# Evacuating projections from two engines, and moving one head's projections out of the normalisation stage, in a pre-norm transformer layer

## The chip, the cores and the metric

One Trainium2 chip, all 8 cores. Each core runs the same program on its own share of the work. The metric is the device time in microseconds of the slowest core.

## The reference

The kernel computes one pre-norm layer: causal attention with 16 heads of 128, then a gated feed-forward network whose weights are 8-bit integers with a zero point of 128. The input is 4 sequences of 2048 tokens by 2048 features.

```python
x = x + attn(layernorm(x), Wqkv, bqkv, Wo, bo)
x = x + ffn(layernorm(x), gate_w, gate_scale, up_w, up_scale, down_w, down_scale)

# attn: kqv = x @ Wqkv + bqkv, split into q, k, v of 16 heads of 128
scores = einsum('bsnh,btnh->bnst', k, q) / sqrt(128)   # the upper triangle is kept, -10000 below it
attn = softmax(scores, axis=2)
out = einsum('bnkq,bknh->bqnh', attn, v).reshape(b, s, 2048) @ Wo + bo

# ffn, W = (w - 128) * scale
y = einsum('bsi,hi->bsh', silu(x @ Wg.T) * (x @ Wu.T), Wd)
```

## The kernel before, in words

Two cores share a sequence. Each normalises all 2048 rows of the sequence (needed for K and V) and its own 1024 rows again (for Q), computes all 16 heads for its own 8 query tiles of 128 rows, and then the output projection and the feed-forward network for those rows.

The program is written as one list of instructions for each engine (class `Plan`). Each engine runs its list strictly in order; `p.wait` puts a semaphore wait into one list. So the order in which Python emits the work is the order on each engine.

**Start.** GpSimd loads small constants one after another, then issues the weights of head 0 (`emit_wqkv_dma(0)`, converted to bf16 on the way), then, after the wait `wqkv_extra[1] = [bcast_st]`, the weights of head 1, and then `wo_bf`, one large transfer that converts the whole output projection from fp32 to bf16 in device memory. PE meanwhile broadcasts two bias rows (`BOROW`, `DSROW`) over the partitions by matmuls; `bcast_st` is the end of the last of them.

**Normalisation stage.** 16 row tiles of the sequence ("f", 0 to 15) and then 8 of the core's own rows ("q"). For row tile k, SyncE loads 1 MB into `XT[k % 2]` (after the normalisation of row tile k-2), VectorE takes the statistics, ScalarE the square root, and VectorE the reciprocal and the normalised tile `XTM`. Only after that are the transposes of row tile k-1 emitted (`do_transposes`, 16 on PE, copied out by ScalarE into `XHF` or `XQF`), followed by the projection units that are woven in behind that row tile by the tables `weave` (head 0) and `weave2` (head 1). At the end the Q units 8 and 9 of heads 0 and 1 run.

**A projection unit** (`emit_proj_unit(hh, u)`) is 16 matmuls of 128x512 into the one PSUM bank `PJP`, which is then evacuated with a bias by ScalarE. Units 0 to 3 make K (into `KS`), 4 to 7 make V (into `VF`, which PE transposes, and VectorE or ScalarE copies into `VS`), 8 and 9 make Q (into `QH`, scaled). The next unit waits for the evacuation (`pjp_rel`).

**Attention stage.** Head h, query tiles j = 0 to 7, with `ext = 256 * (j + 1)` keys. Emitted in this order for each tile: scores on PE into `SC`; on VectorE the mask is added to the last 256 columns and the negated maximum taken; on ScalarE the exponential with its sum (`ev_exp`); on VectorE the reciprocal and the scaling of `PT` (`ev_pn`); then the projection units of head h+1 that belong to tile j; then `emit_tav()` for tile j-1, which is groups of four transposes on PE, copied out by VectorE (group buffer 0) or ScalarE (buffer 1) into `PS`, and the matmuls with V into `OP`, copied out by ScalarE. Heads 1 to 14 carry ten units for the next head: one each in tiles 0, 1, 2, 4, 5 and 6, two in tiles 3 and 7. Head 0 carries only the four V units of head 1, and head 15 none. The weights of head h+1 go into `WQKVB[(h+1) % 2]`, requested by GpSimd once the last matmul that reads that buffer is done.

After attention come the output projection (streaming `wo_bf`), the second normalisation, and the feed-forward network, which the change does not touch.

Of the kernel before, what the change touches and what calls it, by code (L numbers as in the profile page):

```python
# [7 lines left out]
F32 = mybir.dt.float32  # L8
# [11 lines left out]
HEADS = 16  # L20
# [175 lines left out]
def build_nc(debug_taps=()):  # L196
# [21 lines left out]
    def at(name, shape, dtype, off_kb):  # L218
        off = base + int(off_kb * KB)
        esz = {F32: 4, BF16: 2, U8: 1}[dtype]  # L220
        end = off + int(np.prod(shape[1:])) * esz
        assert end <= nc.sbuf_top, f"{name}: {end} > {nc.sbuf_top}"
        return nc.alloc_sbuf_tensor_at(name, shape, dtype, offset=off)
# [20 lines left out]
    DSROW = at("DSROW", [1, 2048], F32, 158)  # L244
    XT = [at(f"XT{i}", [128, 2048], F32, 118 + 8 * i) for i in range(2)]
    XTM = [at(f"XTM{i}", [128, 2048], BF16, 166 + 4 * i) for i in range(2)]
# [138 lines left out]
    def emit_wqkv_dma(hh):  # L385
        par = hh % 2
        p.wait("gpsimd", [proj_last_mm[par], wqkv_extra[par]])
        ev_wqkv[hh] = p.op("gpsimd", "dma_start", out=WQKVB[par][:, :],
                           in_=row2d(fpc(f"wqkv{hh}", 128 * 6144), 128),
                           inc=f"sw{par}", dma=True)  # L390

    def emit_proj_unit(hh, u):
        nonlocal vf_rel, pjp_rel
        par = hh % 2
        if u < 4:
# [4 lines left out]
            for c in range(NCH):  # L400
# [5 lines left out]
            proj_last_mm[par] = ev_mm  # L406
            p.wait("scalar", [ev_mm, ks_rel[par]])
            ev = p.op("scalar", "activation",
                      KS[par][:, sg * 512:(sg + 1) * 512], PJP[:, :],
                      AF.Identity, bias=BQKV[:, 3 * hh + 1:3 * hh + 2], inc=SS)  # L410
            pjp_rel = ev
            if sg == 3:
                ks_ready[hh] = ev
        elif u < 8:
# [5 lines left out]
            for c in range(NCH):  # L420
# [5 lines left out]
            proj_last_mm[par] = ev_mm  # L426
            p.wait("scalar", [ev_mm, vf_rel[vslot]])
            ev = p.op("scalar", "activation",
                      VF[vslot][:, :], PJP[:, :],
                      AF.Identity, bias=BQKV[:, 3 * hh + 2:3 * hh + 3], inc=SS)  # L430
            pjp_rel = ev
            b = tp_ctr[0] % 2
# [17 lines left out]
        else:  # L450
# [3 lines left out]
            for c in range(NCH):  # L454
# [5 lines left out]
            proj_last_mm[par] = ev_mm  # L460
            p.wait("scalar", [ev_mm, qh_rel[par], qbs_ev])
            ev = p.op("scalar", "activation",
                      QH[par][:, tg * 512:(tg + 1) * 512], PJP[:, :],
                      AF.Identity, bias=QBS[:, hh:hh + 1], scale=RS128,
                      inc=SS)
            pjp_rel = ev
            if tg == 1:
                q_ready[hh] = ev

    emit_wqkv_dma(0)  # L470
    wqkv_extra[1] = [bcast_st]
    emit_wqkv_dma(1)
    wo_bf = nc.dram_tensor("wo_bf", [2 * NCH * 128 * 1024], BF16,
# [6 lines left out]

    xt_rel = [None, None]
    xtm_rel = [None, None]
    xt_readers = [None, None]
    p.wait("tensor", consts_ev)
    weave = {3: [0], 5: [4], 7: [1], 9: [5], 11: [2], 13: [6], 15: [3, 7]}
    weave2 = {5: [0], 9: [1], 13: [2], 15: [3]}
    tiles = [("f", i) for i in range(NCH)] + [("q", i) for i in range(QT)]
    pend = None

    def do_transposes(job):  # L490
        nonlocal xqf_done
        kind, i, par, ev_norm = job
        if kind == "q":
            ev_t, ev_c = transpose16(XTM[par], XQF, i * 128, 1024, ev_norm,
                                     TP, tp_rel, copies="scalar")
            xqf_done = ev_c
        else:
            ev_t, ev_c = transpose16(XTM[par], XHF, i * 128, 2048, ev_norm,
                                     TP, tp_rel, copies="scalar")
            xhf_tile_ev[i] = ev_c  # L500
            for u in weave.get(i, []):
                emit_proj_unit(0, u)
            for u in weave2.get(i, []):
                emit_proj_unit(1, u)
        xtm_rel[par] = ev_t
# [17 lines left out]
    do_transposes(pend)  # L523
    for hh in (0, 1):
        for u in (8, 9):
            emit_proj_unit(hh, u)
    x_done = xt_readers[0] + xt_readers[1] + xtm_rel
    xhf_done = xhf_tile_ev[NCH - 1]

    tap("XHF", XHF[:, :], [128, NCH * 2048], BF16, [xhf_done])  # L530
# [68 lines left out]
    for h in range(HEADS):  # L599
        par = h % 2  # L600
        if 1 < h + 1 < HEADS:
            emit_wqkv_dma(h + 1)
        if h + 1 >= HEADS:
            units = []
        elif h == 0:
            units = [4, 5, 6, 7]
        else:
            units = list(range(10))
        nq = len(units)
        for j in range(QT):  # L610
# [6 lines left out]
            if j <= 3:  # L617
                off = (j % 2) * 1024
                p.wait("tensor", [sc_half_rel[j % 2], ks_ready[h],
                                  q_ready[h]])  # L620
            else:
                off = 0
                p.wait("tensor", [sc_half_rel[0], sc_half_rel[1], sc_rel,
                                  ks_ready[h], q_ready[h]])
# [34 lines left out]
            hi = (nq * (j + 1)) // QT  # L659
            for u in units[lo:hi]:  # L660
                emit_proj_unit(h + 1, u)
# [254 lines left out]
```

How the kernel before makes its waits and increments, by code:

```python
    def wait(self, eng, rel):  # L159
        for sem, val in _evs(rel):
            if val is None or val <= 0:
                continue
            self.sem(sem)
            assert val <= self.cnt[sem], \
                f"wait {eng} {sem}>={val} exceeds planned {self.cnt[sem]}"
            key = (eng, sem)
            if self.lastw.get(key, 0) >= val:
                continue
            self.lastw[key] = val
            s = self.sems[sem]
            self.ops[eng].append(lambda e, s=s, v=val: e.wait_ge(s, v))
# [10 lines left out]
        def f(e, meth=meth, args=args, kw=kw, s=s, n=n):  # L182
            r = getattr(e, meth)(*args, **kw)
            if s is not None:
                r.then_inc(s, n)
```

## Time and profile before

| | us |
|---|---|
| median of 2 runs | 3081.49 (3078.83 to 3084.15) |
| the profiled execution, its own time | 3088.28 |
| its span, slowest core (core 2) | 3086.7 |
| spans of the other seven cores | 3062.8 to 3075.3 |
| PE busy | 2459.7 (80%) |
| VectorE busy | 946.3 (31%) |
| ScalarE busy | 788.1 (26%) |

The span runs from the first to the last instruction on a core. On core 2 the start and the normalisation stage fill the time to about 325 us, attention runs to about 1432, the output projection to about 1700, and the feed-forward network takes the rest. Busy time of PE counts matmuls whose ends are modelled. In rows of a timeline the columns are start, duration, engine, line, operation, output and inputs, count, and in brackets the idle time of the engine before it and what ended it. Every instruction is recorded under one helper's line, so rows are told apart by their tiles: `PJP` is a projection unit, `SC` the scores, `TP` transposes, `OP` the product with V.

### The profile page before, as it was taken

The page shows a single profiled execution, that of the slowest core. Times are in us where ns is not written, and L with a number is a line of the kernel's source. Part 1 is how long each engine was busy: PE and PEld are TensorE (multiplying, and loading weights), DVE is VectorE, ACT ScalarE, POOL GpSimd, SP SyncE. Part 2 cuts the span into 40 slices and gives each one's busy share as a digit, 9 for nine tenths or more (in the row PEclk, how much of TensorE's full clock was granted, in tenths as well). Part 3 has the DMA queues.
Part 4 walks back from the last instruction along what each step waited for, and adds up shares of the span by engine and source line. Part 5 has one row for each costly group of instructions (what it writes and reads, how often), then busy time and mean ns, then how long its engine had stood idle before and what let it go on. Part 6 is the DMA issues. An engine that isn't in the chain of part 4 may idle for free.

```text
span 3086.7 us, 31159 instructions; the slowest of 8 cores (3062.8 to 3086.7 us)
## 1 busy us (share of the span) xinstructions
PE 2459.7 (80%) x12624; PEld 1158.1 (38%) x12624; DVE 946.3 (31%) x1172; ACT 788.1 (26%) x1076; POOL 34.2 (1%) x61
## 2 busy tenths in 40 slices
PE   2065677777787778764565899999999999999998
PEld 0033343333343344332222444444444444444443
DVE  1155333333333333332323223232222222222322
ACT  0033333333333333331000321313031312213130
POOL 0000000000000000000000000000000000000000
PEclk9986899999999999986787899999999999999999
DMA  6933111111111111014343100101010101101012
GB/s 103 137 137 109 31 31 22 21 21 21 21 21 21 21 21 38 4 46 143 132 136 109 51 31 32 51 21 62 11 62 11 54 29 41 42 31 52 21 42 109
DMA packets 30860, 162.04 MB, mean 52 GB/s; under 512 B 2592, under 2 KB 2640, under 8 KB 23296
## 3 DMA queue, kind: packets, MB, share of 16 engines
q0 software_dynamic: 9600, 67.78, 9.8%
q1 hardware_dynamic: 20832, 90.71, 8.6%
q8 instruction: 102, 1.67, 0.2%
q10 hardware_dynamic: 288, 1.57, 0.1%
q14 instruction: 38, 0.31, 0.0%
HBM read 185.74 MB, written 16.78 MB: 66 GB/s over the span
## 4 chain that ended last, share of the span: by engine, by line
PE 69%; DVE 11%; ACT 7%; issue 6%; DMA 3%; another core or an unknown queue 2%; DVEq 0%; ACTq 0%; POOL 0%; POOLq 0%; SPq 0%
PE PB L183 36%; PE SC L183 14%; PE PJP L183 14%; DVE STAT L183 6%; PE TP L183 3%; PE OP L183 3%; DMA WOC<-wo_bf 2%; DVE YS L183 2%; ACT VF L183 1%; ACT PS L183 1%; ACT PT L183 1%; DVE SC L183 1%; DVE PS L183 1%; ACT PTB L183 1%
## 5 line engine op out<-in xcount | busy, mean ns | idle before, releaser
L183 PE MATMUL PJP<-XHF,WQKVB 128*128 128x512 bf16 x2048 | 491.8, 396 | 18.1 <-ACT KS L183 13.9
L183 PE MATMUL PB<-YF,GD 128*128 128x512 bf16 x2048 | 457.0, 382 | 21.0 <-DVE YS L183 18.3
L183 PE MATMUL PB<-YF,UD 128*128 128x512 bf16 x2048 | 452.5, 379 | 0.0
L183 PEld LDWEIGHTS PJP<-XHF,WQKVB 128*128 128x128 bf16 x2048 | 206.9, 102 | 278.4 <-issue 71.2
L183 PEld LDWEIGHTS PB<-YF,GD 128*128 128x128 bf16 x2048 | 200.9, 98 | 267.7 <-issue 30.7
L183 DVE SCALAR_TENSOR_TENSOR HBUF<-PB,USC,SIG 128x1024 bf16<-128x1024 f32 x64 | 82.2, 1284 | 682.1 <-PE PB L183 682.1
L183 PEld LDWEIGHTS PB<-YF,UD 128*128 128x128 bf16 x2048 | 200.3, 98 | 241.7
L183 ACT ACTIVATE SIG<-PB,GSC 128x1024 f32<-128x1024 f32 x64 | 71.3, 1114 | 739.4 <-PE PB L183 739.4
L183 PE MATMUL SC<-DDG,HBUF 128*128 128x512 bf16 x1024 | 226.2, 379 | 12.4 <-DVE HBUF L183 12.4
L183 PE MATMUL PB<-DDG,HBUF 128*128 128x512 bf16 x1024 | 226.2, 379 | 0.0
L183 PE MATMUL OP<-PS,VS 128*128 128x128 bf16 x1152 | 127.8, 237 | 119.8 <-DVE PS L183 65.4
L183 ACT ACTIVATE UD<-GUD 128x2048 bf16<-128x2048 uint8 x64 | 122.2, 1910 | 246.9 <-PE PB L183 246.9
L183 PE MATMUL SC<-WOC,OS 128*128 128x512 bf16 x512 | 137.7, 434 | 59.4 <-DMA WOC<-wo_bf 39.7
L183 DVE TENSOR_REDUCE STAT<-SC 128x1 f32<-128x256 f32 (+7 forms) x128 | 173.9, 1358 | 13.9 <-DVE SC L183 0.9
L183 PE MATMUL PJP<-XQF,WQKVB 128*128 128x512 bf16 x512 | 139.3, 434 | 36.0 <-ACT QH L183 35.2
L183 PE MATMUL TP<-IDENT,XTM 128*128 128x128 bf16 x384 | 43.5, 267 | 147.0 <-ACT XHF L183 112.9
L183 PEld LDWEIGHTS SC<-DDG,HBUF 128*128 128x128 bf16 x1024 | 99.6, 98 | 135.1 <-issue 16.1
L183 DVE SCALAR_TENSOR_TENSOR DDG<-GUD,DSBC 128x2048 bf16<-128x2048 uint8 x64 | 146.0, 2282 | 0.0
L183 PEld LDWEIGHTS PB<-DDG,HBUF 128*128 128x128 bf16 x1024 | 100.2, 98 | 120.8
L183 PEld LDWEIGHTS OP<-PS,VS 128*128 128x128 bf16 x1152 | 78.1, 103 | 159.2 <-issue 153.3
L183 DVE TENSOR_TENSOR SC<-SC,MASKS 128x256 f32<-128x256 f32 x128 | 55.4, 433 | 256.7 <-PE SC L183 256.7
L183 ACT ACTIVATE PTB<-SC,STAT 128x512 bf16<-128x512 f32 (+1 forms) x64 | 85.0, 1327 | 167.3 <-DVE STAT L183 167.3
(68 smaller groups left out, 1640.9 us busy)
## 6 DMA issues: line engine op xcount, KB each, us to landing
GUD<-u_blob SPq DMA_DIRECT2D x62, 768.0 KB, 4.1
WQKVB<-f_blob POOLq DMA_DIRECT2D x16, 1536.0 KB, 11.5
XT<-x_full SPq DMA_DIRECT2D x16, 1024.0 KB, 4.8
WOC<-wo_bf SPq DMA_DIRECT2D x16, 1024.0 KB, 5.7
WOC<-wo_bf POOLq DMA_DIRECT2D x16, 1024.0 KB, 6.4
wo_bf<-f_blob POOLq DMA_DIRECT2D x1, 8192.0 KB, 94.7
XT<-x_q SPq DMA_DIRECT2D x8, 1024.0 KB, 4.8
YS<-x_q POOLq DMA_DIRECT2D x8, 1024.0 KB, 5.1
```

Source lines behind the costliest of these rows:

```text
L183: r = getattr(e, meth)(*args, **kw)
```

## The change

It has four parts. (1) The buffers `XT` of the row tiles move to the place in SBUF that the bias rows, head 1's weights and head 1's K use; the first two row loads therefore wait for `bcast_st`, and head 1's weights are no longer requested at the start but in head 0's attention, after the last row tile (`x_done`). (2) No projection unit of head 1 runs in the normalisation stage any more; head 0's attention carries all ten. (3) A new function `pj_evac` counts evacuations of `PJP` over the whole program and gives the odd ones to ScalarE, the even ones to VectorE. (4) The scores of tiles 0 to 3 also wait for `sc_rel`, the last exponential of the previous head that used the whole of `SC`.

```diff
--- before.py
+++ after.py
@@ -242,7 +242,7 @@
     YF = at("YF", [128, NCH * 1024], BF16, 118)
     BOROW = at("BOROW", [1, 2048], F32, 150)
     DSROW = at("DSROW", [1, 2048], F32, 158)
-    XT = [at(f"XT{i}", [128, 2048], F32, 118 + 8 * i) for i in range(2)]
+    XT = [at(f"XT{i}", [128, 2048], F32, 150 + 8 * i) for i in range(2)]
     XTM = [at(f"XTM{i}", [128, 2048], BF16, 166 + 4 * i) for i in range(2)]
     WQKVB = [at("WQKVB0", [128, 6144], BF16, 178.5),
              at("WQKVB1", [128, 6144], BF16, 150)]
@@ -389,6 +389,26 @@
                            in_=row2d(fpc(f"wqkv{hh}", 128 * 6144), 128),
                            inc=f"sw{par}", dma=True)
 
+    pj_ctr = [0]
+
+    def pj_evac(out_ap, bias_ap, scale, wait_evs):
+        nonlocal pjp_rel
+        pj_ctr[0] += 1
+        if pj_ctr[0] % 2:
+            p.wait("scalar", wait_evs)
+            ev = p.op("scalar", "activation", out_ap, PJP[:, :],
+                      AF.Identity, bias=bias_ap, scale=scale, inc=SS)
+        else:
+            p.wait("vector", wait_evs)
+            if scale == 1.0:
+                ev = p.op("vector", "tensor_scalar", out_ap, PJP[:, :],
+                          bias_ap, None, op0=ALU.add, inc=SV)
+            else:
+                ev = p.op("vector", "tensor_scalar", out_ap, PJP[:, :],
+                          scale, bias_ap, op0=ALU.mult, op1=ALU.add, inc=SV)
+        pjp_rel = ev
+        return ev
+
     def emit_proj_unit(hh, u):
         nonlocal vf_rel, pjp_rel
         par = hh % 2
@@ -404,11 +424,9 @@
                              start=(c == 0), stop=(c == NCH - 1),
                              inc=ST if c == NCH - 1 else None)
             proj_last_mm[par] = ev_mm
-            p.wait("scalar", [ev_mm, ks_rel[par]])
-            ev = p.op("scalar", "activation",
-                      KS[par][:, sg * 512:(sg + 1) * 512], PJP[:, :],
-                      AF.Identity, bias=BQKV[:, 3 * hh + 1:3 * hh + 2], inc=SS)
-            pjp_rel = ev
+            ev = pj_evac(KS[par][:, sg * 512:(sg + 1) * 512],
+                         BQKV[:, 3 * hh + 1:3 * hh + 2], 1.0,
+                         [ev_mm, ks_rel[par]])
             if sg == 3:
                 ks_ready[hh] = ev
         elif u < 8:
@@ -424,11 +442,9 @@
                              start=(c == 0), stop=(c == NCH - 1),
                              inc=ST if c == NCH - 1 else None)
             proj_last_mm[par] = ev_mm
-            p.wait("scalar", [ev_mm, vf_rel[vslot]])
-            ev = p.op("scalar", "activation",
-                      VF[vslot][:, :], PJP[:, :],
-                      AF.Identity, bias=BQKV[:, 3 * hh + 2:3 * hh + 3], inc=SS)
-            pjp_rel = ev
+            ev = pj_evac(VF[vslot][:, :],
+                         BQKV[:, 3 * hh + 2:3 * hh + 3], 1.0,
+                         [ev_mm, vf_rel[vslot]])
             b = tp_ctr[0] % 2
             tp_ctr[0] += 1
             p.wait("tensor", [ev, tp_rel[b]])
@@ -458,18 +474,13 @@
                              start=(c == 0), stop=(c == NCH - 1),
                              inc=ST if c == NCH - 1 else None)
             proj_last_mm[par] = ev_mm
-            p.wait("scalar", [ev_mm, qh_rel[par], qbs_ev])
-            ev = p.op("scalar", "activation",
-                      QH[par][:, tg * 512:(tg + 1) * 512], PJP[:, :],
-                      AF.Identity, bias=QBS[:, hh:hh + 1], scale=RS128,
-                      inc=SS)
-            pjp_rel = ev
+            ev = pj_evac(QH[par][:, tg * 512:(tg + 1) * 512],
+                         QBS[:, hh:hh + 1], RS128,
+                         [ev_mm, qh_rel[par], qbs_ev])
             if tg == 1:
                 q_ready[hh] = ev
 
     emit_wqkv_dma(0)
-    wqkv_extra[1] = [bcast_st]
-    emit_wqkv_dma(1)
     wo_bf = nc.dram_tensor("wo_bf", [2 * NCH * 128 * 1024], BF16,
                            kind="Internal")
     ev_wobf = p.op("gpsimd", "dma_start",
@@ -478,12 +489,11 @@
                        "(p n) -> p n", p=2048),
                    inc="swo", dma=True)
 
-    xt_rel = [None, None]
+    xt_rel = [bcast_st, bcast_st]
     xtm_rel = [None, None]
     xt_readers = [None, None]
     p.wait("tensor", consts_ev)
     weave = {3: [0], 5: [4], 7: [1], 9: [5], 11: [2], 13: [6], 15: [3, 7]}
-    weave2 = {5: [0], 9: [1], 13: [2], 15: [3]}
     tiles = [("f", i) for i in range(NCH)] + [("q", i) for i in range(QT)]
     pend = None
 
@@ -500,8 +510,6 @@
             xhf_tile_ev[i] = ev_c
             for u in weave.get(i, []):
                 emit_proj_unit(0, u)
-            for u in weave2.get(i, []):
-                emit_proj_unit(1, u)
         xtm_rel[par] = ev_t
 
     for k, (kind, i) in enumerate(tiles):
@@ -521,11 +529,11 @@
             do_transposes(pend)
         pend = (kind, i, par, ev_norm)
     do_transposes(pend)
-    for hh in (0, 1):
-        for u in (8, 9):
-            emit_proj_unit(hh, u)
+    for u in (8, 9):
+        emit_proj_unit(0, u)
     x_done = xt_readers[0] + xt_readers[1] + xtm_rel
     xhf_done = xhf_tile_ev[NCH - 1]
+    wqkv_extra[1] = x_done
 
     tap("XHF", XHF[:, :], [128, NCH * 2048], BF16, [xhf_done])
     tap("XQF", XQF[:, :], [128, NCH * 1024], BF16, [xqf_done])
@@ -598,15 +606,9 @@
     tp_rel_tp = tp_rel
     for h in range(HEADS):
         par = h % 2
-        if 1 < h + 1 < HEADS:
+        if h + 1 < HEADS:
             emit_wqkv_dma(h + 1)
-        if h + 1 >= HEADS:
-            units = []
-        elif h == 0:
-            units = [4, 5, 6, 7]
-        else:
-            units = list(range(10))
-        nq = len(units)
+        nq = 10 if h + 1 < HEADS else 0
         for j in range(QT):
             ext = 256 * (j + 1)
             nb = 2 * (j + 1)
@@ -616,7 +618,7 @@
             rinv = STAT[:, sl + 2:sl + 3]
             if j <= 3:
                 off = (j % 2) * 1024
-                p.wait("tensor", [sc_half_rel[j % 2], ks_ready[h],
+                p.wait("tensor", [sc_half_rel[j % 2], sc_rel, ks_ready[h],
                                   q_ready[h]])
             else:
                 off = 0
@@ -657,7 +659,7 @@
                          PT[pbuf][:, 0:ext], rinv, inc=SV)
             lo = (nq * j) // QT
             hi = (nq * (j + 1)) // QT
-            for u in units[lo:hi]:
+            for u in range(lo, hi):
                 emit_proj_unit(h + 1, u)
             emit_tav()
             pend_tile[0] = (h, par, j, nb, pbuf, ev_pn)
```

## Rows read from the trace of the kernel before

**Rows 1.** Busy time by stage: stretch, length, engines (instructions), granted clock, DMA share, GB/s

```profile
144.00:325.00 181.00, 112.47 (x616) 55.25 (x617) 88.84 (x149) 61.76 (x126) 0.54 (x1) 0.76 0.36 120
325.00:385.00 60.00, 35.70 (x214) 18.39 (x213) 23.68 (x42) 21.45 (x38) 0.53 (x1) 0.81 0.09 17
385.00:1372.00 987.00, 776.82 (x4771) 389.62 (x4769) 345.63 (x619) 357.71 (x648) 6.86 (x13) 0.94 0.11 22
```

**Rows 2.** Chain that ended last, normalisation stage: start us, us, what

```profile
61.84 46.55 another core or an unknown queue
...
113.49 30.50 another core or an unknown queue
```

**Rows 3.** GpSimd in order of time: start us, us, engine, line, operation, [idle before]

```profile
25.43 0.55 POOL L183 DMA_DIRECT2D WQKVB<-f_blob  x1
48.92 0.54 POOL L183 DMA_DIRECT2D WQKVB<-f_blob  x1 [22.94 <-PE SC L183]
```

**Rows 4.** DMA issues of the page, last column us from issue to landing

```profile
WQKVB<-f_blob POOLq DMA_DIRECT2D x16, 1536.0 KB, 11.5
...
wo_bf<-f_blob POOLq DMA_DIRECT2D x1, 8192.0 KB, 94.7
```

**Rows 5.** Busy time of a stretch before the second weight load

```profile
40.00:45.00 5.00, 3.79 (x5) 1.73 (x6) 1.07 (x1) 0.00 (x0) 0.00 (x0) 1.00 0.05 10
```

**Rows 6.** Timeline, all engines, around row tile 9's woven units

```profile
200.35 2.47 DVE L183 BATCH_NORM_STATS2 STAT<-XT 128x6 f32<-128x512 f32 x4
...
206.30 0.69 ACT L183 ACTIVATE VF<-PJP,BQKV 128x512 bf16<-128x512 f32 x1 [5.37 <-PE PJP L183]
...
211.65 0.28 ACT L183 ACTIVATE STAT<-STAT 128x1 f32<-128x1 f32 x1
...
213.64 2.46 DVE L183 BATCH_NORM_STATS2 STAT<-XT 128x6 f32<-128x512 f32 x4
...
218.56 2.47 DVE L183 BATCH_NORM_STATS2 STAT<-XT 128x6 f32<-128x512 f32 x4
```

**Rows 7.** Timeline of PE at the end of the normalisation stage

```profile
317.06 3.61 PE L183 MATMUL PJP<-XQF,WQKVB 128*128 128x512 bf16 x16 [0.93 <-ACT QH L183]
...
325.05 0.49 PE L183 MATMUL SC<-KS,QH 128*128 128x256 bf16 x2
```

**Rows 8.** Timeline, all engines, head 8, tiles 1, 3, 4 and 6

```profile
888.46 0.69 ACT L183 ACTIVATE KS<-PJP,BQKV 128x512 bf16<-128x512 f32 x1 [1.34 <-PE PJP L183]
888.58 0.29 DVE L183 COPY PS<-TP 128x256 bf16<-128x256 bf16 x1 [0.74 <-PE TP L183]
...
889.13 0.27 PE L183 MATMUL OP<-PS,VS 128*128 128x128 bf16 x2 [0.66 <-DVE PS L183]
...
898.94 0.49 DVE L183 TENSOR_SCALAR PTB<-PTB,STAT 128x1024 bf16<-128x1024 bf16 x1
898.95 0.69 ACT L183 ACTIVATE KS<-PJP,BQKV 128x512 bf16<-128x512 f32 x1 [0.38 <-PE PJP L183]
...
910.56 0.69 ACT L183 ACTIVATE VF<-PJP,BQKV 128x512 bf16<-128x512 f32 x1
...
911.03 0.55 DVE L183 TENSOR_SCALAR PT<-PT,STAT 128x1280 bf16<-128x1280 bf16 x1
...
928.59 0.68 ACT L183 ACTIVATE VF<-PJP,BQKV 128x512 bf16<-128x512 f32 x1
...
929.06 0.69 DVE L183 TENSOR_SCALAR PT<-PT,STAT 128x1792 bf16<-128x1792 bf16 x1
```

**Rows 9.** Timeline, all engines, head 8, tile 7

```profile
939.33 5.14 PE L183 MATMUL PJP<-XQF,WQKVB 128*128 128x512 bf16 x16 [2.36 <-ACT QH L183]
...
944.56 0.69 ACT L183 ACTIVATE QH<-PJP,QBSB 128x512 bf16<-128x512 f32 x1 [5.38 <-PE PJP L183]
944.79 0.42 DVE L183 COPY PS<-TP 128x512 bf16<-128x512 bf16 x1 [4.72 <-PE TP L183]
```

**Rows 10.** VectorE groups in head 8: busy us, mean ns, idle before

```profile
L183 DVE TENSOR_REDUCE STAT<-SC 128x1 f32<-128x512 f32 x1 | 0.7, 691 | 0.1
```

## The prediction

> **What bounds the kernel now.** I read the busy time by stage first. In heads 1 to 14 PE is busy 777 of 987 us and its clock stands at 0.94, VectorE is busy 346 and ScalarE 358 [rows 1]: no engine is full, so the order of work on PE, with the waits in it, sets the time. The period of such a head is 987/14 = 70.5 us with ten projection units; head 0 with four takes 60.0 [rows 1]. So a unit in attention costs about 10.5/6 = 1.75 us, although its matmuls alone take 3.6: most of it runs while a softmax is under way. The normalisation stage is different. Its chain shows first 46.6 us and then 30.5 us in which nothing but row tiles 2 and 3 is awaited [rows 2]. They coincide with the wo_bf transfer, issued at about 49.5 behind the weights of head 1 [rows 3] and landed 94.7 us later, at 144.1 [rows 4], which is when row tile 3 arrives (113.5 + 30.5 = 144.0, [rows 2]). After that the stage is a relay between VectorE, ScalarE and PE. The reader is to see two places: the start, set by DMA, and the heads, set by waits between units.
>
> **Part 1, the early transfers.** Head 0's weights are issued at 25.4, and by 40 the DMA engines have nothing to do (share 0.05, [rows 5]) until head 1's weights are issued at 48.9 [rows 3]. Those take 11.5 us [rows 4], so wo_bf itself moves from about 60.4 to 144.1, 83.7 us, and two row tiles squeeze in beside it. After the change wo_bf follows head 0's weights directly: about 40 + 83.7 = 123.7. In exchange the row loads start at about 48.5 instead of 1, so only row tiles 0 and 1 get through beside it, where tiles 2 and 3 did before. At 123.7 the kernel therefore stands at tile 1; two more at the undisturbed cadence of 218.56 - 213.64 = 4.9 us [rows 6] bring tile 3 to 133.5 against 144.0. **Minus 10.5.** From below: if both loads land well before wo_bf ends, tile 3 starts at 123.7, minus 20. From above: if each row load takes the 46.6 us that one waited before, tile 1 lands at 48.5 + 93.2 = 141.7 and tile 3 starts at 151.5, plus 7.5. I take the middle value because wo_bf's own end is what released tile 3 before.
>
> **Part 2, head 1's units leave the normalisation stage.** Four K units go from behind row tiles 5, 9, 13 and 15. What one costs there is small, because only the square root queues behind it on ScalarE. Behind tile 9 the next square root comes at 211.65 and the next statistics at 213.64, 2.0 later; V unit 5 of head 0 ended at about 206.3, when ScalarE could evacuate it [rows 6]. After the change that evacuation is on VectorE (it is the fourth), ahead of the statistics that now run at 200.35: they move to 206.3 + 0.69 + 0.06 = 207.05, take 2.47, aggregation and handover 0.45, square root at 209.95, a gain of 1.7 rather than the 4.5 of the whole unit. Part 3 eats the rest. Behind tile 15 it is the same, also 1.7. Behind tiles 5 and 13 V's transposed copy already sits on VectorE, ahead of the statistics, so only head 1's evacuation, with its handover 0.8, goes. Together 2 x 1.7 + 2 x 0.8 = **minus 5.0**. At the end of the stage head 1's two Q units go: head 0's last Q is evacuated just before 317.06, and the first scores come at 325.05 [rows 7]: **minus 8.0**. The sum of the stage is -23.5.
>
> Head 0 now carries ten units like the others: 60.0 becomes 70.5, **plus 10.5**, before part 3. Its weights cost nothing: requested when the last transposes are done, ahead of head 0's two Q units (6.5 + 3.6 us of matmuls and two evacuations, some 12 us with the handovers), and landing 11.5 later [rows 4]. If the transfer were twice as slow, head 0 would wait some 10 us for its first unit.
>
> **Part 3, VectorE evacuates every second unit.** Ten units per head keep the parity: units 1, 3, 5, 7 and 9 go to VectorE, in tiles 1, 3, 4, 6 and 7. VectorE needs about the same time: reading 512 fp32 of PSUM takes it 691 ns in a maximum [rows 10], ScalarE's evacuation 0.69 [rows 8]. (The Trainium skill, "VectorE: DVE Perf Modes", section on the TRN2 errata, gives VectorE 120 cycles plus one per fp32 element of PSUM at 0.96 GHz, which would be 0.66; by it the 75 evacuations would be 2 us shorter in all. No row before has this operation, so neither figure is confirmed.) What changes is the queue. The exponential stands ahead of the evacuation on ScalarE, but on VectorE the reciprocal and the scaling of PT stand there too, and these follow the exponential. Read in head 8, with 0.06 between two instructions:
> - tile 4: ScalarE starts at 910.56; the scaling ends at 911.03 + 0.55 = 911.58, so VectorE starts at 911.64: +1.08 [rows 8]
> - tile 6: 928.59 against 929.06 + 0.69 + 0.06 = 929.81: +1.22 [rows 8]
> - tile 3: 898.95 against 898.94 + 0.49 + 0.06 = 899.49: +0.54 [rows 8], and unit 4 waits for it
> - tile 1: the evacuation itself is on time, but tile 0's copy to PS, at 888.58 on VectorE beside it, must follow at 888.46 + 0.69 + 0.06 = 889.21: +0.63, less 0.1 that the matmul at 889.13 had waited beyond the copy's end at 888.87 [rows 8]: +0.5
> - tile 7: the same, copy from 944.79 to 944.56 + 0.75 = 945.31: +0.52 [rows 9]
>
> In each case the next thing on PE's list is what is late (V's transposes, the next unit, the product with V), behind it the next tile's scores, and so the whole head. Sum 3.9 us per head. Heads 0 to 14: 15 x 3.9 = **plus 58.5**. From below: if the delays fell where PE waits for something later anyway, 0. From above: one full evacuation plus scaling at each, 5 x 1.4 = 7 per head, 105. I take 3.9, since PE's next instruction in these rows names the evacuation or the copy as its releaser.
>
> **The clock.** Unit 9 runs 5.14 us behind a wait of 2.36, where 3.61 is the full-speed duration [rows 7, 9]; with four units in the head the mean grant is 0.81, with ten 0.94 [rows 1]. PE idles longer after the change, so some further stretch may fall to the low level (1.2 of 2.4 GHz). One more slow unit per head would cost 1.5; I take a third, 0.5 x 15 = **plus 7.5** (bounds 0 and 45, two slow units per head).
>
> **Part 4** costs nothing: the exponential it waits for is ahead, on ScalarE, of copies that PE has already waited for in tile 6 and unit 9. If it did wait, it would be the tail of one exponential, under 2 us a head.
>
> **Sum.** -23.5 + 10.5 + 58.5 + 7.5 = +53. From the profiled execution's 3088.3 that is 3141; the runs' median is 6.8 lower, so 3134.5, 1.7% slower. The rest of the program stays.
>
> **Rivals.**
> A. PE's clock falls as well in two places per head: 45 instead of 7.5, +90, 3172. For it speaks that waits grow most in tiles 4 and 6, next to the slow unit of tile 7; against it that the grant is 0.94 with waits above 1 us already present. Chance 0.18.
> B. The evacuation's delays are covered by later waits, 0.5 per head: -23.5 + 10.5 + 7.5 = -5.5, 3076. For it, PE is busy only 79% in these heads; against it, the rows show PE next in line. Chance 0.13.
> C. The other side: ScalarE is the one that is late, and each even evacuation brings PE forward by its 0.69: -13 - 75 x 0.69 = -65, 3016. It decides only if ScalarE still has other work ahead of the evacuation once VectorE has finished the scaling; in [rows 8] ScalarE is first in all five. The Trainium skill, "TensorEngine Tiling (Array Packing)", section "PSUM Bottleneck", advises using both engines for evacuation, which is this case; the trace so far speaks against it, ScalarE being busy 36%. Chance 0.03.
> D. The first row loads starve beside wo_bf: +7.5 instead of -10.5, so +71, 3152. For it, the 46.6 us of [rows 2]; against it, that wo_bf's end releases them. Chance 0.10.
> The forecast itself has 0.56, with its own range 3108 to 3158.
>
> **How the numbers follow.** The range 3084 to 3180 leaves out C, most of B and the upper third of A, under 2 in 10. Slower by over 2% (about what a measurement can tell from no change), above 3143: most of A, D and a quarter of the forecast, 0.38. Faster: C, 0.03. The rest, 0.59, lies within 2%.
>
> **What would show it.** In the profile after: wo_bf landing near 121 to 124 and row tile 3's statistics near 133; the first scores near 302; head 0 near 75 us; heads 1 to 14 at 74 to 75 instead of 70.5, with VF and KS evacuations on VectorE right behind the scaling and PE's transposes of VF idle before them by a microsecond more; the grant in these heads 0.92 to 0.94. A head period under 71.5 would show the queue argument wrong, one above 76 the clock; first scores after 315 would show the DMA argument wrong.

## The result and the profile after

The changed kernel takes 3133.7 us (median of 9 runs), the kernel before 3081.45 (8 runs beside them): a ratio of 1.0167, 95% interval 1.0155 to 1.0178. It is slower, by 52 us, and by less than 2%. In some executions one half of the chip ran at a lower clock; every ratio, and the time of every experiment below, comes from undisturbed ones, and where an experiment had only one of these its table says so.

Two rows of the page after, the busy times and one DMA issue (last column us to landing); its span is 3128.6 us, that of the slowest of the 8 cores (3115.5 to 3128.6):

```profile
PE 2482.7 (79%) x12624; PEld 1168.4 (37%) x12624; DVE 1000.5 (32%) x1252; ACT 738.1 (24%) x996; POOL 34.2 (1%) x61
...
wo_bf<-f_blob POOLq DMA_DIRECT2D x1, 8192.0 KB, 95.5
```

The page's core is now core 7. The rows of before are of core 2, whose span in that execution was 13 us longer than core 7's (2 of them by the first scores, 7 more in head 0 and heads 1 to 14), so the account by stage compares core 7 with core 7 (span 3073.7 before, 3128.6 after). The "first scores" are the start of VectorE's first maximum of head 0, and a head lasts from one such maximum of tile 0 to the next.

| core 7, us | before | after | difference | predicted |
|---|---|---|---|---|
| statistics of row tile 3 start | 144.5 | 126.8 | -17.7 | -10.5 |
| from there to the first scores | 179.6 | 165.5 | -14.1 | -13.0 |
| head 0 | 59.5 | 73.0 | +13.5 | +14.9 |
| heads 1 to 14, each | 69.9 | 75.1 | +5.2, together +73.1 | +4.4, together +61.6 |
| head 15 | 61.0 | 61.3 | +0.3 | 0 |
| all behind attention | 1651.0 | 1650.8 | -0.2 | 0 |
| sum | 3073.7 | 3128.6 | +54.9 | +53 |

Cores differ by a few us within one execution (before, row tile 3 starts between 137.5 and 144.5 and a head of 1 to 14 takes 69.8 to 70.3). The mean of all eight cores gives -13.9, -14.1, +12.8 and +4.8 per head (together +67.6) for the first four rows: core 7 gained more at the start and lost more in the heads than the average core.

Busy time of heads 1 to 14 after (same columns as [rows 1]):

```profile
365.00:1416.00 1051.00, 804.80 (x4765) 400.77 (x4763) 391.65 (x687) 312.47 (x574) 6.87 (x13) 0.91 0.11 20
```

PE's grant in heads 1 to 14 went from 0.94 [rows 1] to 0.91, ScalarE is busy 45 us less, VectorE 46 us more (per 987 and 1051 us): the work moved as written, and neither engine was full before or after.

The chain at the start of the normalisation stage after, to be read beside [rows 2]:

```profile
43.58 50.23 another core or an unknown queue
...
100.14 16.55 another core or an unknown queue
116.78 2.48 DVE STAT L183 x4
...
121.81 4.88 DMA XT<-x_full
126.78 2.48 DVE STAT L183 x4
```

Instead of waits of 46.6 and 30.5 us for row tiles 2 and 3 there are waits of 50.2 and 16.6 us for row tiles 0 and 1, and one ordinary load of 4.9. GpSimd in order of time, beside [rows 3]:

```profile
19.56 0.59 POOL L183 DMA_DIRECT2D wo_bf<-f_blob  x1
279.37 0.54 POOL L183 DMA_DIRECT2D WQKVB<-f_blob  x1 [259.22 <-PE TP L183]
```

wo_bf is issued at 19.6 instead of 49.5, and lands 95.5 later, at 115.1. Row tile 1's statistics follow at 116.8, row tile 3's at 126.8.

What PE did around these places in head 8 of the kernel before (core 2), to be read with [rows 8] and [rows 9]: the start of units 1, 3, 5 and 7, and the instruction that waits for each evacuation or copy in tiles 3, 4, 6 and 7.

```profile
884.75 3.62 PE L183 MATMUL PJP<-XHF,WQKVB 128*128 128x512 bf16 x16
...
895.24 3.62 PE L183 MATMUL PJP<-XHF,WQKVB 128*128 128x512 bf16 x16
899.78 3.61 PE L183 MATMUL PJP<-XHF,WQKVB 128*128 128x512 bf16 x16 [0.93 <-ACT KS L183]
...
906.85 3.62 PE L183 MATMUL PJP<-XHF,WQKVB 128*128 128x512 bf16 x16
911.39 0.38 PE L183 MATMUL TP<-IDENT,VF 128*128 128x128 bf16 x4 [0.93 <-ACT VF L183]
...
923.88 4.36 PE L183 MATMUL PJP<-XHF,WQKVB 128*128 128x512 bf16 x16
929.41 0.38 PE L183 MATMUL TP<-IDENT,VF 128*128 128x128 bf16 x4 [1.17 <-ACT VF L183]
...
945.37 0.38 PE L183 MATMUL OP<-PS,VS 128*128 128x128 bf16 x4 [0.45 <-DVE PS L183]
```

The timeline of head 8 after (core 7), tiles 1, 3, 4 and 6:

```profile
896.97 3.62 PE L183 MATMUL PJP<-XHF,WQKVB 128*128 128x512 bf16 x16
...
900.69 0.75 DVE L183 TENSOR_SCALAR KS<-PJP,BQKV 128x512 bf16<-128x512 f32 x1 [0.63 <-PE TP L183]
901.36 0.28 DVE L183 COPY PS<-TP 128x256 bf16<-128x256 bf16 x1
...
901.90 0.27 PE L183 MATMUL OP<-PS,VS 128*128 128x128 bf16 x2 [1.20 <-DVE PS L183]
...
908.01 3.62 PE L183 MATMUL PJP<-XHF,WQKVB 128*128 128x512 bf16 x16
...
911.71 0.49 DVE L183 TENSOR_SCALAR PTB<-PTB,STAT 128x1024 bf16<-128x1024 bf16 x1
912.11 0.75 DVE L183 TENSOR_SCALAR KS<-PJP,BQKV 128x512 bf16<-128x512 f32 x1
...
913.00 3.61 PE L183 MATMUL PJP<-XHF,WQKVB 128*128 128x512 bf16 x16 [1.38 <-DVE KS L183]
...
920.36 5.01 PE L183 MATMUL PJP<-XHF,WQKVB 128*128 128x512 bf16 x16
...
924.59 0.55 DVE L183 TENSOR_SCALAR PT<-PT,STAT 128x1280 bf16<-128x1280 bf16 x1
925.48 0.75 DVE L183 TENSOR_SCALAR VF<-PJP,BQKV 128x512 bf16<-128x512 f32 x1 [0.34 <-PE PJP L183]
...
926.38 0.38 PE L183 MATMUL TP<-IDENT,VF 128*128 128x128 bf16 x4 [1.01 <-DVE VF L183]
...
938.88 4.29 PE L183 MATMUL PJP<-XHF,WQKVB 128*128 128x512 bf16 x16
...
944.06 0.69 DVE L183 TENSOR_SCALAR PT<-PT,STAT 128x1792 bf16<-128x1792 bf16 x1
944.66 0.74 DVE L183 TENSOR_SCALAR VF<-PJP,BQKV 128x512 bf16<-128x512 f32 x1
...
945.55 0.38 PE L183 MATMUL TP<-IDENT,VF 128*128 128x128 bf16 x4 [2.39 <-DVE VF L183]
```

and tile 7:

```profile
956.65 5.30 PE L183 MATMUL PJP<-XQF,WQKVB 128*128 128x512 bf16 x16 [2.36 <-ACT QH L183]
...
962.06 0.75 DVE L183 TENSOR_SCALAR QH<-PJP,QBSB 128x512 bf16<-128x512 f32 x1 [5.01 <-PE PJP L183]
...
962.73 0.41 DVE L183 COPY PS<-TP 128x512 bf16<-128x512 bf16 x1
...
963.28 0.38 PE L183 MATMUL OP<-PS,VS 128*128 128x128 bf16 x4 [0.89 <-DVE PS L183]
```

This is the mechanism that was forecast. In tiles 3 and 6 VectorE's evacuation (912.11, 944.66) starts as the scaling of PT ends, and in tiles 1 and 7 the copy to PS (901.36, 962.73) stands behind the evacuation. PE's next instruction names VectorE as what it waited for. From the start of the unit to the instruction that waits for it, the price of each place is:

| place | before | after | measured | predicted |
|---|---|---|---|---|
| tile 1, unit 1 to product with V | 4.38 | 4.93 | +0.55 | +0.5 |
| tile 3, unit 3 to unit 4 | 4.54 | 4.99 | +0.45 | +0.54 |
| tile 4, unit 5 to transposes of V | 4.54 | 6.02 | +1.48 | +1.08 |
| tile 6, unit 7 to transposes of V | 5.53 | 6.67 | +1.14 | +1.22 |
| tile 7, unit 9 to product with V | 6.04 | 6.63 | +0.59 | +0.52 |

Together 4.2 against a predicted 3.9, from one head of core 2 before and of core 7 after. In tile 4 the difference is the clock: the scaling ends at 925.14, but unit 5 itself, 3.62 before, takes 5.01 and is evacuated at 925.48. The clock granted from 920.36 to 925.40 is 0.72; in unit 5 of head 8 before (core 7, 897.91 to 901.50) it is 1.00. By these rows some 0.6 of the 4.2 are slower matmuls (0.4 in tile 4, 0.2 in unit 9 of tile 7), and the queue alone makes about 3.6.

### The profile page after: what moved, and what is told of

It reads as the page before. It is cut to its first block, busy times and chain, and to the rows that moved or that the text cites. A ratio compares the mean times of both kernels' runs of the same rounds, so it can differ in the third digit from the quotient of the medians.

```text
span 3128.6 us, 31132 instructions; the slowest of 8 cores (3115.5 to 3128.6 us)
## 1 busy us (share of the span) xinstructions
PE 2482.7 (79%) x12624; PEld 1168.4 (37%) x12624; DVE 1000.5 (32%) x1252; ACT 738.1 (24%) x996; POOL 34.2 (1%) x61
## 4 chain that ended last, share of the span: by engine, by line
PE 68%; DVE 13%; issue 7%; ACT 6%; DMA 3%; another core or an unknown queue 2%; DVEq 0%; ACTq 0%; POOL 0%; POOLq 0%; SPq 0%
PE PB L183 36%; PE SC L183 14%; PE PJP L183 13%; DVE STAT L183 7%; PE OP L183 3%; PE TP L183 3%; DMA WOC<-wo_bf 2%; DVE YS L183 2%; ACT PTB L183 2%; ACT PS L183 1%; ACT PT L183 1%; DVE SC L183 1%; DVE PS L183 1%; DVE VF L183 1%
## 5 line engine op out<-in xcount | busy, mean ns | idle before, releaser
L183 PE MATMUL PJP<-XHF,WQKVB 128*128 128x512 bf16 x2048 | 503.7, 402 | 26.0 <-DVE KS L183 21.0
L183 PE MATMUL SC<-WOC,OS 128*128 128x512 bf16 x512 | 131.2, 419 | 61.2 <-DMA WOC<-wo_bf 41.6
L183 ACT COPY PS<-TP 128x512 bf16<-128x512 bf16 (+1 forms) x175 | 95.4, 545 | 231.1 <-PE TP L183 231.1
## 6 DMA issues: line engine op xcount, KB each, us to landing
wo_bf<-f_blob POOLq DMA_DIRECT2D x1, 8192.0 KB, 95.5
```

Source lines behind the costliest of these rows:

```text
L183: r = getattr(e, meth)(*args, **kw)
```

## The experiments

Each experiment is an edit of one of the two kernels. The table has the figures of all; the first scores, head 0 and the mean of heads 1 to 14 are those of core 7. Each ratio is taken against executions of the kernel before made beside the experiment; beside e1 to e4 it took 3086.7 us, beside the others 3081.0 to 3081.3. The first run with ScalarE only (e1) gave no time of its own; its profile and its repetition (e12) give the figures.

| run | made from | time, us | first scores | head 0 | heads 1 to 14 |
|---|---|---|---|---|---|
| before | | 3081.5 | 324.0 | 59.5 | 69.9 |
| after | | 3133.7 | 292.3 | 73.0 | 75.1 |
| e1 / e12, ScalarE only | after | 3057.9 | 293.8 / 288.3 | 66.7 / 68.5 | 70.2 / 70.2 |
| e2, alternating only | before | 3161.6 | 327.5 | 60.4 | 75.1 |
| e3, evacuation ahead of the scaling | after | 3081.4 (one) | 294.9 | 69.8 | 70.9 |
| e4, other parity | after | 3130.0 (one) | 301.7 | 72.1 | 73.9 |
| e5, wo_bf ahead of head 1's weights | before | 3075.0 (one) | 310.2 | 59.2 | 69.6 |
| e6, row loads after the constants | before | 3072.8 (one) | 320.2 | 60.0 | 70.3 |
| e8, VectorE for four units only | after | 2986.2 | 294.5 | 63.5 | 65.4 |
| e9, ScalarE only, wo_bf in pieces | after | 3001.1 | 225.9 | 68.7 | 69.7 |
| e10, e8 and e9 together | after | 2924.0 | 230.2 | 65.7 | 65.4 |
| e11, VectorE for unit 8 only | after | 3029.8 (one) | 292.6 | 65.7 | 68.2 |

### Part 3 undone: ScalarE evacuates everything

```diff
-        if pj_ctr[0] % 2:
+        if True:
```

> The changed kernel with every evacuation of PJP on ScalarE again; parts 1, 2 and 4 of the change stay. My theory: the wait of VectorE's evacuation behind the reciprocal and the scaling is what costs the heads their time, so the periods of heads 1 to 14 go back from 75.1 to 69.9 us, 15 x 5.2 = 78 us in all, and the normalisation stage gains about 3.4 us, because the statistics no longer stand behind two evacuations: about 3052 us, period 70. Rival (the heads are slower because all ten units of head 1 and the later weight request moved, or because of the extra wait on the scores): the period stays near 75 and the time near 3130.

> The changed kernel with ScalarE-only evacuation once more, for its time beside the others (the first time only one die was undisturbed): 3056 us, period 69.9. If the alternating evacuation were not the whole of the loss it would be above 3081.

The repetition's 3057.9 us (two executions, 3056.4 and 3059.4) is 0.9924 of the kernel before (0.9902 to 0.9945). Heads 1 to 14 return to 70.2. So parts 1, 2 and 4 together gain 24 us, and the alternating evacuation costs 76 us on top of them. The rival, that the loss comes from moving ten units or from the added wait, falls. The 3.4 us in the normalisation stage can't be told: the first scores come at 288.3 in one execution of this kernel and at 293.8 in another.

### Part 3 alone

The function `pj_evac` of the change and its three calls are put into the kernel before, and nothing else.

> The kernel before with the alternating evacuation alone (part 3); transfers and the order of units are those of before. My theory: heads 1 to 14 take 75.1 instead of 69.9 us (+73), head 0 with its four V units some 2 us more, the normalisation stage some 5 more: about 3161 us. Rival (two engines for evacuation help or do nothing, the loss is from the moved units): 3081 or less.

3161.6 us, ratio 1.0235 (1.021 to 1.0259), heads at 75.1: the same period as in the full change, with none of the other parts. That is 75 us above the kernel before beside it, and heads 1 to 14 alone give 14 x 5.2 = 73.

### The same evacuations, ahead of the scaling

```diff
-            p.wait("vector", ev_exp)
-            ev_ri = p.op("vector", "reciprocal", rinv, ssum, inc=SV)
...
             for u in range(lo, hi):
                 emit_proj_unit(h + 1, u)
+            p.wait("vector", ev_exp)
+            ev_ri = p.op("vector", "reciprocal", rinv, ssum, inc=SV)
...
```

The scaling moves along with the reciprocal. The same units still go to VectorE, by the same instruction.

> The changed kernel, alternating evacuation kept, with the reciprocal and the scaling of PT emitted behind the projection units of the tile, so that VectorE evacuates first. My theory (the queue on VectorE): in tiles 3, 4 and 6 the delay goes, in tiles 1 and 7 the copy to PS still stands behind the evacuation; the cost falls from 5.2 to about 1 us per head, period about 71, time 3134 - 15 x 4.2 = about 3071 us. Rival 1 (an evacuation on VectorE is itself slower for PE, whatever stands ahead of it): the period stays above 74, time above 3120. Rival 2 (half of the cost is the clock that falls from any longer wait): between, about 3100.

The period is 70.9 and the time 3081.4. Tiles 3, 6 and 7 of a head in its timeline (core 4, the slowest):

```profile
892.43 0.75 DVE L183 TENSOR_SCALAR KS<-PJP,BQKV 128x512 bf16<-128x512 f32 x1 [1.70 <-PE PJP L183]
...
893.33 3.61 PE L183 MATMUL PJP<-XHF,WQKVB 128*128 128x512 bf16 x16 [1.01 <-DVE KS L183]
...
921.94 0.75 DVE L183 TENSOR_SCALAR VF<-PJP,BQKV 128x512 bf16<-128x512 f32 x1 [1.42 <-PE PJP L183]
922.26 0.19 ACT L183 ACTIVATION_READ_ACCUMULATOR PT<-SC,STAT 128x1 f32 x1
...
937.99 0.75 DVE L183 TENSOR_SCALAR QH<-PJP,QBSB 128x512 bf16<-128x512 f32 x1 [8.11 <-PE PJP L183]
...
938.91 0.75 DVE L183 TENSOR_SCALAR PTB<-PTB,STAT 128x2048 bf16<-128x2048 bf16 x1
939.58 0.42 DVE L183 COPY PS<-TP 128x512 bf16<-128x512 bf16 x1
940.15 0.38 PE L183 MATMUL OP<-PS,VS 128*128 128x128 bf16 x4 [1.82 <-DVE PS L183]
```

In tile 3 the evacuation (892.43) now starts when the unit's matmuls end, and in tile 6 (921.94) even before ScalarE has finished the exponential (its sum is read at 922.26). The cost of VectorE's evacuation was its place in the queue: five of them per head remain, and 4.2 of the 5.2 us are gone. Rival 1, a fixed price for an evacuation on VectorE, would have kept the period above 74, and rival 2, half of the cost by the clock, would have put the time near 3100: both fall.

The full ScalarE-only version is still 24 us faster, or 19 if the same cores (4 to 7) of this profile and of e1's, made beside it, are compared: 11 in heads 1 to 14, 3.5 before the first scores, 2.5 in head 0. The exchange of order has a price of its own. In tiles 1 and 7 the copy to PS now stands behind the evacuation and also behind the moved reciprocal and scaling (939.58 behind 937.99 and 938.91), and PE waits 1.82 for it, where it waited 0.89 in the changed kernel.

### The other parity

```diff
-        if pj_ctr[0] % 2:
+        if pj_ctr[0] % 2 == 0:
```

> The changed kernel with the odd evacuations on VectorE and the even ones on ScalarE: units 0, 2, 4, 6 and 8 of a head. My theory prices the places from the trace of the kernel before: tile 0 +0.4 (copy behind the evacuation), tile 2 -0.4 (there the copy is on ScalarE), tile 3 second unit 0.1, tile 5 +1.2, tile 7 first unit +1.6, sum 2.9 us per head and 0.5 to 1 for the clock: period 73.3 to 73.8, about 3108 us. Rival (the price is per evacuation, wherever it stands): five per head as in the change, period 75, 3134 us.

The period is as priced, 73.9, which is 3.7 above ScalarE only for five evacuations per head where the first parity costs 4.9: the price belongs to the place. The time was not as expected. 3130 instead of 3108: the first scores come at 301.7 instead of 292.3, because in the normalisation stage this parity puts the K units of head 0 on VectorE, where they hold up the statistics of a row tile: on core 7, around K unit 0, the statistics of row tile 6 start 17.4 us after those of row tile 4, where it was 13.8 in the changed kernel, and around K unit 1 the same from row tile 7 to 10 takes 22.5 instead of 18.4. I had priced the heads only.

### VectorE only where it is free

```diff
-        if pj_ctr[0] % 2:
+        if not on_dve:
...
-                         [ev_mm, ks_rel[par]])
+                         [ev_mm, ks_rel[par]], in_attn[0] and u in DVE_UNITS)
...
```

(the same for V and Q, with `DVE_UNITS = (2, 6, 7, 8)` and `in_attn` set behind the normalisation stage), with the reciprocal and the scaling behind the units, as in the experiment before the last.

> The changed kernel with ScalarE evacuating everything except units 2, 6, 7 and 8 in the attention stage, which go to VectorE, and the reciprocal and scaling emitted behind the units. Those four are where the trace of before has VectorE idle when the unit's matmuls end while ScalarE is still in the exponential (tiles 5, 6 and 7) or has a copy to PS next (tile 2). My theory: tile 7 -1.4, tile 5 -0.4, tile 2 -0.4, tile 6 -0.2 us, 2.4 per head against all on ScalarE: period 67.5 instead of 69.9, about 3020 us. Rival (VectorE's evacuation never pays): period 70 or more, 3055 us.

2986.2 us, 0.9693 of the kernel before (0.9665 to 0.9721). The sign is right and the size is doubled: 4.8 us per head where 2.4 were expected. Tile 7 in its timeline:

```profile
873.31 1.97 ACT L183 ACTIVATE PTB<-SC,STAT 128x2048 bf16<-128x2048 f32 x1 [4.36 <-DVE STAT L183]
874.23 0.75 DVE L183 TENSOR_SCALAR QH<-PJP,QBSB 128x512 bf16<-128x512 f32 x1 [1.01 <-PE PJP L183]
...
875.12 3.61 PE L183 MATMUL PJP<-XQF,WQKVB 128*128 128x512 bf16 x16 [1.01 <-DVE QH L183]
```

Unit 8 is evacuated at 874.23, while the exponential (873.31, 1.97 long) is running, and unit 9 starts 1.0 us after unit 8 ended; in [rows 9] it waited 2.36 and then took 5.14. Here it takes 3.61. A part of the surplus is the clock: what the ten units of a head take above 3.62 each, on core 7 in the mean of heads 1 to 14, is 2.0 us with ScalarE only and 0.6 here, 1.4 less. With the 2.4 of the waits that explains 3.8; about 1 us of the gain is left without an account.

Against ScalarE only this kernel differs in two things, the four evacuations and the place of the scaling. No run has the second alone with ScalarE evacuating, so how the 4.8 us divide between them is not shown; the same holds for the next experiment.

### Unit 8 alone: queue or clock

```diff
-    DVE_UNITS = (2, 6, 7, 8)
+    DVE_UNITS = (8,)
```

> As the run with four units on VectorE, but only unit 8 (tile 7, the first of two units in the longest exponential) goes to VectorE; wo_bf stays one transfer at the start. It separates the queue from the clock. Queue alone: unit 9 starts 1.4 us earlier, period 68.5 instead of 69.9, about 3035 us. Queue and clock: PE then waits 1.0 instead of 2.4 us ahead of unit 9, which runs at the full clock (3.6 instead of 5.1 us), period 67.0, about 3012 us.

Neither expectation is met. The period is 68.2, a gain of 2.0: more than the 1.4 of the queue and less than the 2.9 of queue and clock. The Q units of tile 7 do run at full speed (core 7):

```profile
960.68 3.62 PE L183 MATMUL PJP<-XQF,WQKVB 128*128 128x512 bf16 x16
965.30 3.61 PE L183 MATMUL PJP<-XQF,WQKVB 128*128 128x512 bf16 x16 [1.01 <-DVE QH L183]
```

so the 1.5 us of unit 9 came back, but the grant from 400 to 1250 us rose only from 0.94 to 0.95, against 0.98 with four units on VectorE: a part of the low clock had moved to other matmuls. On core 7 unit 9 takes 3.61 in all of heads 1 to 14, where with ScalarE only it took 5.3 in nine of them, but unit 6 in tile 5 now takes 4.5 to 4.9 in thirteen heads, where it took 4.4 to 4.9 in seven. A wait's price is not a constant that adds up place by place.

### The start: which transfer holds the row tiles

```diff
-    wqkv_extra[1] = [bcast_st]
-    emit_wqkv_dma(1)
     wo_bf = nc.dram_tensor("wo_bf", [2 * NCH * 128 * 1024], BF16,
...
                    inc="swo", dma=True)
+    wqkv_extra[1] = [bcast_st]
+    emit_wqkv_dma(1)
```

> The kernel before with two lines exchanged: wo_bf is issued on GpSimd ahead of head 1's weights. My theory (the normalisation stage cannot pass row tile 3 before wo_bf ends, and wo_bf itself takes 84 us): it ends near 124 instead of 144, row tile 3's statistics come at about 124, the first scores about 20 us earlier, 3062 us. Rival (the row loads are slow by themselves next to any weight load): row tile 3 stays within 5 us of 144 and the time near 3080.

On the page's core (core 5) wo_bf is issued at 26.6 and lands 97.0 later. The statistics of row tile 3 on core 7:

```profile
129.82 2.47 DVE L183 BATCH_NORM_STATS2 STAT<-XT 128x6 f32<-128x512 f32 x4 [15.79 <-DMA XT<-x_full]
```

Row tile 3 starts at 129.8 instead of 144.5: 14.7 earlier, where the end of wo_bf near 123 had promised 20. The direction holds, the release does not: when wo_bf ended, row tile 3 was still some microseconds from complete, with head 1's weights now next in the queue. The first scores gain 13.8 on core 7, and the time 6. In the mean of the eight cores row tile 3 gains 10.7 and the first scores 9.3.

### The start: the constants

```diff
-    xt_rel = [None, None]
+    xt_rel = [consts_ev, consts_ev]
```

> The kernel before, but the first two row loads wait for the constants. It measures whether the constants, which GpSimd loads one by one, are held up by the row loads issued at the same time: in the changed kernel their last one is issued at 18.5 us instead of 24.1 to 25.2. My theory: it is the row loads; the last constant is issued at about 18.5 to 19, wo_bf ends 6 us earlier, the first scores come 6 us earlier, about 3075 us. Rival (chance between executions): still at 24 to 25, and 3081 us or more.

GpSimd's timeline on core 7:

```profile
19.65 0.55 POOL L183 DMA_DIRECT2D WQKVB<-f_blob  x1
...
43.61 0.57 POOL L183 DMA_DIRECT2D wo_bf<-f_blob  x1
```

Head 0's weights are issued at 19.7 against 25.7 on the same core before (25.4 on core 2, [rows 3]), wo_bf at 43.6 against 50.7. So the row loads of the kernel before delay the chain of small constant loads, which each wait for the last, by about 6 us (the first of them, 32 KB, lands 8.3 us after its issue before, 2.1 here and 2.0 in the changed kernel). Not all of the 6 us reaches the later stages: row tile 3 starts 3.7 us earlier in the mean of the cores, and the first scores 3.9 earlier on core 7, which is less than the cores differ among themselves (316 to 326 before). The one time is 8 lower than the kernel before beside it. The change removes this by making the row loads wait for the broadcast. It was not in my sum.

### The start: wo_bf out of the way

wo_bf is cut into 16 transfers of 128 rows, one issued on GpSimd in each head behind `emit_wqkv_dma`:

```diff
             emit_wqkv_dma(h + 1)
+        emit_wobf(h)
```

> The changed kernel with ScalarE-only evacuation, and wo_bf cut into 16 transfers of 1/16, one issued per head in the attention stage. Against the run with ScalarE only it changes the DMA at the start alone. My theory: with nothing beside them the row loads take 5 us each, row tile 3's statistics come near 65 instead of 126 us, first scores near 230 instead of 292, about 2995 us. Rival (the stage is bound by its relay of engines as well, or the pieces delay head weights later): less than 40 us gained, 3015 us or more.

Two executions, 2999.7 and 3002.5. The statistics of the first and the fourth row tile (core 3, the slowest):

```profile
49.59 2.47 DVE L183 BATCH_NORM_STATS2 STAT<-XT 128x6 f32<-128x512 f32 x4 [3.78 <-DMA XT<-x_full]
...
65.71 2.46 DVE L183 BATCH_NORM_STATS2 STAT<-XT 128x6 f32<-128x512 f32 x4
```

Row tile 3 starts at 65.7 on this core, where it started at 128.1 with ScalarE only, and the four follow each other at 5 to 6 us. The first scores come at 226.7 there instead of 289.7, so the waits of [rows 2] were wo_bf's alone, and the relay behind them doesn't take the gain of some 62 us back. The whole gains 57: on this core head 0 takes 74.8 instead of 68.9. What slows it there isn't shown.

### Both together

> Both improvements together on the changed kernel: wo_bf in 16 pieces in the attention stage, and VectorE evacuating only units 2, 6, 7 and 8, with the reciprocal and scaling behind the units. They act in different stages, so the gains should add: against ScalarE only (3056), -56 from the first row loads and -70 from the heads: 2930 us, first scores near 227, period 65. Rival (a faster attention stage runs into the pieces of wo_bf or into the output projection waiting for the last piece): 2950 or more.

2924.0 us, 0.949 of the kernel before (0.9475 to 0.9505). Against 3057.9 the gains were 72 and 57 alone and are 134 together, so they add. PE's grant in its heads 1 to 14 (294 to 1211 us) is 0.98, and the period 65.4.

## Why the prediction was right, point by point

**Where the loss comes from: right, and shown.** The step that VectorE's queue, with reciprocal and scaling ahead, makes five evacuations per head late was tested from three sides: undoing it (3057.9), doing it alone (3161.6), and keeping the evacuations but exchanging the order (3081.4). The rows of the trace gave 3.9 us per head, and the trace after has 4.2 at the same five places, about 3.6 of them without the slower matmuls.

**The heads' size: 5.2 instead of 4.4 on core 7.** The mean of the eight cores is 4.8 (70.1 to 74.9), and 4.5 on core 2, whose rows were priced, so a part of the miss is the choice of the core. Of the 0.8 on core 7, VectorE's evacuation being longer than ScalarE's explains 0.3 (five times 0.06). I priced it by the maximum of 512 elements at 0.691 [rows 10]; the operation itself, with nanoseconds min/median/max, reads

```profile
L183 ACT ACTIVATE KS<-PJP,BQKV x28: 687/687/689, 368.2 to 1356.4; 128x512 bf16<-128x512 f32 x28
L183 DVE TENSOR_SCALAR KS<-PJP,BQKV x28: 742/748/752, 375.1 to 1362.5; 128x512 bf16<-128x512 f32 x28
```

(The formula of the Trainium skill, "VectorE: DVE Perf Modes", section on the TRN2 errata, which gave 0.66, is further off: the measured 0.75 decides.) The 0.06 that I put between two instructions was a little too much: in the rows after, VectorE's evacuation starts 0.09 before the recorded end of the scaling. The term that was too small is the clock, taken at 0.5 per head within bounds of 0 and 3. The matmuls of K and V units, on core 7 from 450 to 1320 us, before:

```profile
L183 PE MATMUL PJP<-XHF,WQKVB 128*128 128x512 bf16 x1616 | 374.2, 385 | 12.1 <-ACT KS L183 12.1
```

and after:

```profile
L183 PE MATMUL PJP<-XHF,WQKVB 128*128 128x512 bf16 x1504 | 362.7, 397 | 16.5 <-DVE KS L183 16.5
```

12 ns more on each of 128 per head is 1.5 us of PE time, part of which lies under a softmax. The timelines of heads 1 to 14 show where: unit 5 takes 4.9 to 5.2 in eleven of the fourteen heads after and 3.62 in all of them before, unit 9 takes 5.3 in thirteen, where it took 5.1 to 5.3 in nine. What the ten units take above 3.62 each grows from 1.95 to 3.49 us per head. So the one more slow unit per head, of which I took a third, came nearly whole. That these matmuls are long by the clock is shown by the grant of unit 5 (0.72 against 1.00); what made it fall there no run isolates. e8 shows the same link from the other side: the units' surplus fell by 1.4 there. e3 limits it: its grant is 0.97 from 400 to 1250 us, above ScalarE only at 0.94, and yet its heads are 0.7 longer, with longer waits for the copies to PS.

**Head 0: the sum right, its two parts off against each other.** 59.5 to 73.0, forecast 60.0 to 74.9. With ScalarE only it is 66.7 to 68.5, so six more units cost 7 to 9 us, not 10.5, and the evacuations 4.5 to 6.3, not 4.4. Head 1's weights, requested at 279.4, 12.9 before the first maximum, did not delay it: the first unit with them starts at 291.5, right behind the first scores.

**The start: a term was missing.** Row tile 3 gained 17.7 on core 7, and 13.9 in the mean of the cores, where 10.5 was forecast. The step that failed is the one that let wo_bf begin at the same moment as before: the constants came through 6.6 us sooner (head 0's weights right behind 18.5 + 0.56 instead of 25.2 + 0.56 on core 7), because the row loads that used to compete with them now wait. Without that core 7's gain is 11.1; and the forecast 133.5 for row tile 3 becomes 126.9, against 126.8 on core 7 and 127.6 in the mean. The middle value's argument, that wo_bf's own end releases the row tile, held in the changed kernel (115.1, then 116.8) and only roughly in the exchange of two lines.

**From row tile 3 to the first scores: right**, 14.1 against 13.0.

**The rivals.** A (clock in two places, 45 us) happened to about half in PE time (1.5 us more per head in the units, where it wanted 3) and to less in the head's length. B (delays covered, 3076) and the general part of C (ScalarE late, 3016) fell with e2: five evacuations moved to VectorE cost 5.2 us a head. C's point of decision was well placed, though. It said that VectorE pays only if it can be first, and once the scaling no longer stands ahead, at four places it is: the rule of the Trainium skill ("TensorEngine Tiling (Array Packing)", section "PSUM Bottleneck", use both engines) then gives 4.8 us per head (together with the moved scaling), and without that order it costs 5.2. D (row loads starving, 3152) did not come: row tile 0 waited 50 us, but row tile 1 only 17 more.

**The total** was nearer than its parts, and that is luck. On core 7 the start gained 8 more than forecast and heads 1 to 14 lost 11 more. In the mean of the cores it is -28.0 instead of -23.5, +12.8 instead of +14.9 and +67.6 instead of +61.6, together +52.4.

## What to carry to other kernels

When an evacuation moves to another engine, price the queue it joins, not the instruction: read when the producer ends, what the new engine has been given ahead of it, and whether that work waits for the slow thing (here the exponential). An idle share of 65% on VectorE said nothing, since at these places it was waiting for the same exponential. Moving the evacuation to the front of that queue has a price too, for whatever is pushed back (here the copy to PS). And a large transfer with a late deadline belongs where nothing else is loaded: cutting it up and spreading it gained 57 us on top of the 32 that the change gained in that stage.

## What the runs showed that was not expected

- Waits on PE cost more than their length here. Removing an estimated 2.4 us per head gave 4.8 (e8, grant 0.94 to 0.98), and adding about 3.6 cost 5.2 on core 7 (grant 0.95 to 0.91). One place alone (e11) gave 2.0 for 1.4. The units' own duration moved along: per head 1.4 us less in e8, 1.0 less in e11 and 1.5 more in the changed kernel.
- Taking a slow unit away can make another one slow: in e11 unit 9 came back to 3.61, and unit 6 went to 4.5 to 4.9 in thirteen of fourteen heads.
- A chain of small loads is sensitive to large ones: a 32 KB load landed after 8.3 us beside two row loads of 1 MB, and after 2.0 without them.
- A row load of 1 MB, 4.9 us alone, took 46 to 50 us beside the converting transfer wo_bf.
